# A decoder layer on one core: first attention inputs fetched during the projections, last parts stored by another queue

## The chip, the cores and the metric

One Trainium2 chip, one of its cores. A core has five engines that run their own instruction streams and meet at semaphores: TensorE (PE), VectorE (DVE), ScalarE (ACT), GpSimd (POOL) and SyncE (SP). SP, ACT and POOL can issue DMAs. The metric is the device time of one launch in microseconds, as the median of several runs; lower is better.

## What is computed

A pre-norm decoder layer over 8 sequences of 512 rows of 256 values: causal self attention, cross attention with an additive bias and a mask, and a mixture of 8 experts of which each token takes 2, beside a shared one. The parts around which the change is made, cut from the reference:

```python
def attn(inputs, W_qkv, b_qkv, W_out, b_out):
    x = (inputs @ W_qkv + b_qkv).reshape(Bv, HEADS, Sv, -1)
    q, k, v = jnp.split(x, 3, axis=-1)
    qk = jnp.einsum('bhse,bhte->bhst', q, k) * (2 * HIDDEN) ** (-0.5)
    mask = jnp.triu(jnp.full((Sv, Sv), -jnp.inf), k=1)
    attn = jax.nn.softmax(qk + mask, axis=-1)
    return jnp.einsum('bhst,bhte->bhse', attn, v).reshape(Bv, Sv, -1) @ W_out + b_out

def xattn(query, key, value, adj, mask, ...):      # 16 heads of 16 values
    Q, K, V = heads(query, Wq, bq), heads(key, Wk, bk), heads(value, Wv, bv)
    scores = jnp.einsum('bhqd,bhkd->bhqk', Q, K) / sqrt(D) + adj
    weights = jax.nn.softmax(jnp.where(mask == 0, -jnp.inf, scores), axis=-1)
    return jnp.einsum('bhqk,bhkd->bhqd', weights, V) ... @ Wo.T + bo

x = x + attn(layernorm(x), ...)
x = x + xattn(layernorm(x), ctx, ctx, adj, mask, ...)
x = x + ffn(layernorm(x), ...)
```

## The kernel before

The kernel is a row of stages, each a block of its own: prepare_weights, project_self, attention_causal, project_cross, attention_cross, route, feed_forward. A block ends when every engine has reached its end; then POOL clears the stage's semaphores (L79) and all engines meet once more (L80). Between two blocks nothing overlaps: no engine starts the next stage before the slowest one has ended this one. Stages hand data over in DRAM.

**project_self** goes over the 8 batches b. TensorE multiplies the normalised rows by W_qkv (L381), VectorE adds the bias (L459, L460), SP stores the result to scratch_qkv (L342) and loads the queries and keys of the batch before back in another layout (L348). Each batch gives four units u: TensorE turns one (L394), ScalarE rounds it to bf16 (L421, the high part), VectorE takes the rest (L443), ScalarE rounds that (L423, the middle part), VectorE takes what is left (L448, the low part). POOL stores the three parts of a unit, 384 KB, to scratch_parts (L361) once the low part is there. Products of the three bf16 parts give the scores nearly the precision of float32. `steps` writes batches 0 to 2 out, runs batches 3 to 6 in a loop, and writes out batch 7 and two steps that only split; in step b a batch b is projected and batch b-2 is split.

**attention_causal** works on quads, four heads each, 4 quads a batch. `load_stacks` fetches queries and keys of one quad by 8 DMAs: of each of the two one of 192 KB (L482) and three of 64 KB (L486). SP begins the stage with quads 0 and 1 (16 DMAs), waits until POOL has filled the ones of v (L885), then goes on in this order: v of quads 0 and 1 (L834), quad 2 and its v, quad 3 and its v, and then `put_rows`: three 4 KB DMAs (L842) that put the negated row maxima of a quad, which ScalarE has written to mrow (L1056), as three more rows under the queries. TensorE's first product (L950) waits for quad 0, and its second use of the stacks (L985, L986, L989) waits for the DMAs of put_rows for quad 0. POOL builds constants at the start of the stage: v set to ones (L885), three rows of ones under the keys (L887), a triangle named later (L889, L891).

**project_cross** does the same for the cross attention: SP loads (L1114, L1117, L1120), POOL stores x1, v and the parts (L1143, L1147, L1131). **attention_cross** begins with SP fetching quads 0 and 1 (16 DMAs, L482 and L486) and 8 DMAs of v (L573); its first product is L659, and its softmax is L704 on VectorE and L751 on ScalarE.

Only where the order matters here, in project_self and at the start of attention_causal:

```python
            return run  # project_self: steps 0, 1, 2, then Fori(3, B - 1), then B - 1, B, B + 1
                for q in range(2):
                    load(sp, 0, q)
                sp.wait_ge(ones_done, 1)
                for q in range(NQUAD):
                    if q >= 2:
                        load(sp, 0, q)
                    load_v(sp, 0, q)
                ahead(0, 1)
```

## Time and profile before

| | before |
|---|---|
| median of 3 runs | 1912.55 us (1908.97 to 1914.11) |
| the profiled execution | 1918.79 us, of which its span is 1917.2 us |
| mean granted clock of TensorE, share of full | 0.949 |
| busy: TensorE / VectorE / ScalarE / GpSimd | 1686.3 / 1346.0 / 1033.4 / 595.3 us |
| project_self, from its first DMA to that of the next stage | 18.1 to 181.2 us |
| attention_causal | 181.2 to 537.9 us |
| project_cross | 537.9 to 702.0 us |
| attention_cross | 702.0 to 1248 us |

The profile is of one execution; its times are counted from the start of the span. "Busy" leaves out waiting and the issuing of DMAs. A timeline lists instructions in order of time, with the idle time of their engine before them and what ended it in square brackets; SPq is the queue of SP, where the DMAs are issued, and the length of such a row is the time that SP spent issuing, not that of the transfer. Drains are instructions at the end of a block that wait until an engine has finished what it has under way.

### The profile page before, as it was taken

The numbers are of one execution on the slowest core, as the hardware profiler recorded it, in microseconds if no ns is written. First come the engines' busy times: TensorE is split into PE (matmuls) and PEld (weight loads), VectorE is DVE, ScalarE is ACT, GpSimd is POOL, SyncE is SP. The second block draws the span as 40 slices with busy tenths as digits, with TensorE's granted clock in tenths as the row PEclk, the third lists the DMA queues.
The fourth block names the chain that finished last, engine by engine and source line by source line (L and its number), as shares of the span: only waits on it lengthen the run. The fifth ranks groups of instructions, "written<-read, shape, count | busy, mean of one in ns | idle before, by whom it ended". The sixth has DMA issues, their size and how long they took to land. (4 is left out here: it accounts for less than half of the span.)

```text
span 1917.2 us, 39265 instructions
## 1 busy us (share of the span) xinstructions
PE 1686.3 (88%) x10124; PEld 1020.9 (53%) x10125; DVE 1346.0 (70%) x3882; ACT 1033.4 (54%) x2065; POOL 595.3 (31%) x710
## 2 busy tenths in 40 slices
PE   5883899999979959999999999868579799999998
PEld 3552455555446635555556555457435355555554
DVE  3774777777536759898899989734354388888884
ACT  1332576667735549999999999724322122222221
POOL 0013112221235311132213221055157245555541
PEclk8995899999989979999999999979689899999999
DMA  3998555655366753433443443169413223333334
GB/s 126 263 294 202 97 102 105 111 103 99 56 202 227 233 154 71 96 72 86 99 101 66 101 101 79 33 195 314 146 48 94 63 50 55 55 55 55 57 52 121
DMA packets 357215, 222.35 MB, mean 116 GB/s; under 512 B 219205, under 2 KB 333262, under 8 KB 357070
## 3 DMA queue, kind: packets, MB, share of 16 engines
q1 hardware_dynamic: 328470, 151.73, 31.9%
q0 software_dynamic: 28672, 69.75, 15.5%
q8 instruction: 33, 0.54, 0.1%
q14 instruction: 40, 0.33, 0.1%
HBM read 143.35 MB, written 80.81 MB: 117 GB/s over the span
## 5 line engine op out<-in xcount | busy, mean ns | idle before, releaser
L704 DVE CUSTOM_DVE_ANT_0 xa_neg<-xa_sc,kx_bias 128x512 f32<-128x512 f32 x512 | 337.5, 687 | 63.2 <-PE xa_sc L659 53.6
L751 ACT ACTIVATE xa_prob<-xa_neg,xa_nmax 128x512 f32<-128x512 f32 x512 | 352.3, 722 | 26.9 <-DVE xa_nmax L704 24.1
L669 PE MATMUL xa_ptp<-k_ident,xa_prob 128*128 128x128 f32 x2048 | 313.5, 275 | 3.1 <-ACT xa_prob L751 2.0
L1028 DVE CUSTOM_DVE_ANT_0 sa_neg<-sa_sc,kf_causal 128x128 f32<-128x128 f32 (+3 forms) x512 | 232.2, 488 | 86.1 <-PE sa_sc L950 77.2
L669 PEld LDWEIGHTS xa_ptp<-k_ident,xa_prob 128*128 128x128 f32 x2048 | 250.6, 142 | 65.4 <-issue 20.3
L1824 PE MATMUL ff_hp<-xk_w,ff_xgT 128*128 x576 | 260.8, 596 | 0.0
L1063 ACT ACTIVATE sa_pT<-sa_ring 128x512 f32<-128x512 f32 (+3 forms) x512 | 201.2, 444 | 103.7 <-PE sa_ring L989 95.1
L659 PE MATMUL xa_sc<-xa_ks,xa_qs 96*128 96x512 bf16 x512 | 198.1, 388 | 28.3 <-DMA xa_ks<-scratch_parts 28.2
L737 ACT COPY xa_pT<-xa_ptp 128x512 f32<-128x512 f32 x320 | 183.5, 574 | 0.0
L950 PE MATMUL sa_sc<-sa_ks,sa_qs 96*128 96x128 bf16 (+3 forms) x512 | 154.2, 313 | 19.7 <-DMA sa_ks<-scratch_parts 18.0
L1824 PEld LDWEIGHTS ff_hp<-xk_w,ff_xgT 128*128 128x128 f32 x576 | 104.5, 191 | 104.4 <-issue 104.4
L1897 ACT COPY ff_xgT<-ff_tp 128x256 f32<-128x256 f32 x72 | 26.8, 372 | 225.1 <-PE ff_tp L1803 225.1
L640 POOL DMA_DIRECT2D scratch_o<-xa_o x32 | 24.5, 765 | 394.1 <-DVE xa_o L729 370.3
L1740 POOL DMA_INDIRECT scratch_x<-ff_ysb,ff_tok x72 | 115.0, 1598 | 93.2 <-DVE ff_ysb L2104 84.4
L682 PE MATMUL xa_acc<-xa_pT,xa_v 128*32 128x512 f32 x1024 | 136.6, 608 | 1.3 <-DVE xa_o L729 1.3
L737 DVE COPY xa_pT<-xa_ptp 128x512 f32<-128x512 f32 x192 | 131.6, 686 | 0.2 <-PE xa_ptp L669 0.2
L1767 PE MATMUL ff_hp<-ff_xT,xk_w 128*128 128x512 f32 x256 | 116.5, 613 | 14.8 <-DVE ff_hh L2032 12.7
L2089 DVE TENSOR_TENSOR ff_t<-ff_hp,k_b 128x512 f32<-128x512 f32 x144 | 92.7, 686 | 45.1 <-PE ff_hp L1824 44.6
L659 PEld LDWEIGHTS xa_sc<-xa_ks,xa_qs 96*128 96x128 bf16 x512 | 49.9, 98 | 136.1 <-DVE xa_nmax L704 80.1
L985 PE MATMUL sa_ring<-sa_later,km_identb 128*128 128x128 bf16 x512 | 111.2, 223 | 12.6 <-issue 5.6
L986 PE MATMUL sa_ring<-sa_qs,sa_ks 99*128 99x128 bf16 x512 | 110.2, 221 | 0.0
L1731 POOL DMA_INDIRECT ff_xin<-scratch_xn,ff_row x72 | 72.0, 1000 | 113.6 <-PE ff_tp L1803 80.0
(245 smaller groups left out, 2928.6 us busy)
## 6 DMA issues: line engine op xcount, KB each, us to landing
scratch_qkv<-ps_qkv SPq DMA_DIRECT2D x32, 384.0 KB, 3.1
scratch_parts<-ps_parts POOLq DMA_DIRECT2D x32, 384.0 KB, 3.8
scratch_parts<-pc_parts POOLq DMA_DIRECT2D x32, 384.0 KB, 2.7
ps_src<-scratch_qkv SPq DMA_DIRECT2D x64, 128.0 KB, 4.3
kx_mask<-in_mask_Bx1xSxS_ik_dram SPq DMA_DIRECT2D x8, 1024.0 KB, 8.0
rt_raw<-in_L_ffn_w_dram SPq DMA_DIRECT2D x16, 512.0 KB
sa_qs<-scratch_parts SPq DMA_DIRECT2D x32, 192.0 KB, 2.9
sa_qs<-scratch_parts SPq DMA_DIRECT2D x96, 64.0 KB, 2.7
```

The source lines that it names most:

```text
L659: nc.tensor.matmul(sc[:, bank_of(j)], qs[:, q % 2, h, t * P:(t + 1) * P], ks[:, q % 2, h], start=True, stop=True).then_inc(sc_done, 1)
L669: last = nc.tensor.transpose(ptp[:, i % NPT, kt * P:(kt + 1) * P], prob[:, i % NP_, kt * P:(kt + 1) * P], k["ident"][:])
L682: last = nc.tensor.matmul(acc[32 * h:32 * h + 32], v[:, pq % 2, h, kt, :], pT[:, pq % 2, h, :, kt, :], start=kt == 0, stop=kt == TT - 1, t ...
L704: nc.vector.tensor_tensor_reduce(out=neg[:, j % NA], in0=sc[:, bank_of(j)], in1=bias[:, t], scale=-1.0, scalar=HUGE, op0=ALU.add, op1=ALU. ...
L737: copy(pT[:, iq % 2, ih, it].rearrange("p a s -> p (a s)"), ptp[:, i % NPT]).then_inc(sem, 1)
L751: nc.scalar.activation(prob[:, j % NP_], neg[:, j % NA], ACT.Exp, bias=nmax[:, j % NM:j % NM + 1], scale=-1.0).then_inc(prob_done, 1)
L950: nc.tensor.matmul(sc[:, j % NSC, 0:W], qs[0:DEPTH, q, h, t * P:(t + 1) * P], ks[0:DEPTH, q, h, 0:W], start=True, stop=True).then_inc(sc_d ...
L1028: nc.vector.tensor_tensor_reduce(out=neg[:, j % NSC, 0:W], in0=sc[:, j % NSC, 0:W], in1=k["causal"][:, t, 0:W], scale=-1.0, scalar=HUGE, o ...
L1063: nc.scalar.activation(pT[:, iq % 2, h, kt, kt * P:S], st[jj][:, kt * P:S], ACT.Exp).then_inc(exp_done, 1)
L1740: pool.indirect_dma_start(scratch["x2"], bass.IndirectOffsetOnAxis(ap=tok[:, m:m + 1], axis=0), ysb[:, m % R], None, compute_op=ALU.add).t ...
L1767: last = nc.tensor.matmul(hp[:, u % 2, m], k["w13"][:, NE, m, c_, i * P:(i + 1) * P], xT[:, n % 2, c_], start=c_ == 0, stop=c_ == DK - 1)
L1824: last = nc.tensor.matmul(hp[:, qq % 2, n], xgT[:, qq, c_], of_expert(k["w13"], e)[:, n, c_], start=c_ == 0, stop=c_ == DK - 1)
```

## The change

Four things:

1. The stacks of queries and keys, v, the constants and their semaphores are now allocated before the projections, by `hold_stacks`, and handed to both stages ("held"; their names begin with hs for the causal and hx for the cross attention).
2. In project_self ScalarE issues the 8 DMAs of quad 0 of batch 0 before step 6 and the 8 of quad 1 before step 7. For that step 6 is written out, and the loop runs over 3 to 5. POOL builds the constants at the start of project_self.
3. In project_cross SP, after its last loads, issues the 16 DMAs of quads 0 and 1 and the 8 of v.
4. In both projections the parts of batch 7 are stored by SP, which then waits for them; POOL stores those of batches 0 to 6.

```diff
@@ project_self
-                with eng.Fori(3, B - 1) as b:
+                with eng.Fori(3, B - 2) as b:
                     step(eng, b, True, True, True)
+                if between:
+                    between(eng, 0)
+                step(eng, B - 2, True, True, True)
+                if between:
+                    between(eng, 1)
                 step(eng, B - 1, True, True, False)
...
                 steps(sp_step)(sp)
 
+                for u in range(U):
+                    sp.wait_ge(lo_done, (B - 1) * U + u + 1)
+                    sp.dma_start(scratch["parts"][B - 1, u % 2, (u // 2) * P:(u // 2 + 1) * P], parts[:, u]
+                                 ).then_inc(last_out, 16)
+                sp.wait_ge(last_out, 16 * U)
...
-                over_batches(pool, batch)
+                make_constants(pool)
+                over_batches(pool, batch, B - 1)
                 for u in range(U):
-                    pool.wait_ge(parts_out[u], 16 * B)
+                    pool.wait_ge(parts_out[u], 16 * (B - 1))
...
+            def prefetch(act, q):
+                if q == 0:
+                    for u in range(U):
+                        act.wait_ge(parts_out[u], 16)
+                load_causal(act, scratch, held, 0, q)
...
-                steps(act_step)(act)
+                steps(act_step, prefetch)(act)
@@ attention_causal
-                for q in range(2):
-                    load(sp, 0, q)
-                sp.wait_ge(ones_done, 1)
+                sp.wait_ge(held["ones_done"], 1)
@@ project_cross
+                for u in range(U):
+                    sp.wait_ge(parts_out[u], 16)
+                for q in range(2):
+                    load_cross(sp, scratch, held, 0, q)
+                sp.wait_ge(v_out, 16)
+                sp.wait_ge(held["ones_done"], 1)
+                for q in range(2):
+                    load_cross_v(sp, scratch, held, 0, q)
+                for u in range(U):
+                    which, g = UNIT[u]
+                    sp.wait_ge(lo_done, (B - 1) * U + u + 1)
+                    sp.dma_start(scratch["parts"][B - 1, which, g * P:(g + 1) * P], parts[:, u]).then_inc(last_out, 16)
+                sp.wait_ge(last_out, 16 * U)
...
             def store_parts(pool, b, u):
                 which, g = UNIT[u]
+                if isinstance(b, int) and b == B - 1:
+                    return
@@ attention_cross
-                for q in range(2):
-                    load_quad(sp, 0, q)
-                sp.wait_ge(ones_done, 1)
                 loads(sp, 0, True)
```

ScalarE in project_self, before the change, behind the loop over the steps 3 to 6 (`parts` holds the bf16 parts, `up` a turned unit, `rest` what remains of it):

```order
L318 COMPARE_AND_BRANCH
L421 CAST ps_parts<-ps_up 128x512
L423 CAST ps_parts<-ps_rest 128x512
L421 CAST ps_parts<-ps_up 128x512
L423 CAST ps_parts<-ps_rest 128x512
```

and with it, behind the loop over the steps 3 to 5:

```order
L319 COMPARE_AND_BRANCH
L525 DMA hs_qs<-scratch_parts 48x4x512
L529 DMA hs_qs<-scratch_parts 16x4x512 x3
L525 DMA hs_ks<-scratch_parts 48x4x512
L529 DMA hs_ks<-scratch_parts 16x4x512 x3
L445 CAST ps_parts<-ps_up 128x512
L447 CAST ps_parts<-ps_rest 128x512
L445 CAST ps_parts<-ps_up 128x512
L447 CAST ps_parts<-ps_rest 128x512
L252 ACTIVATE ps_sd<-ps_mv,ke_eps 128x4
```

The eight DMAs of quad 0 stand between the last cast of step 5 and the first of step 6; the same eight for quad 1 stand ahead of step 7.

SP at the end of project_self and the start of attention_causal, before:

```order
L348 DMA ps_src<-scratch_qkv 128x8x32 x12
L325 UNCONDITIONAL_BRANCH
L845 UNCONDITIONAL_BRANCH
L482 DMA sa_qs<-scratch_parts 48x4x512
L486 DMA sa_qs<-scratch_parts 16x4x512 x3
L482 DMA sa_ks<-scratch_parts 48x4x512
L486 DMA sa_ks<-scratch_parts 16x4x512 x3
L482 DMA sa_qs<-scratch_parts 48x4x512
L486 DMA sa_qs<-scratch_parts 16x4x512 x3
L482 DMA sa_ks<-scratch_parts 48x4x512
L486 DMA sa_ks<-scratch_parts 16x4x512 x3
L834 DMA sa_v<-scratch_qkv 128x16x16 x2
```

and now:

```order
L354 DMA ps_src<-scratch_qkv 128x8x32 x12
L364 DMA scratch_parts<-ps_parts 128x1536 x4
L331 UNCONDITIONAL_BRANCH
L895 UNCONDITIONAL_BRANCH
L814 DMA hs_v<-scratch_qkv 128x16x16 x2
L525 DMA hs_qs<-scratch_parts 48x4x512
L529 DMA hs_qs<-scratch_parts 16x4x512 x3
L525 DMA hs_ks<-scratch_parts 48x4x512
L529 DMA hs_ks<-scratch_parts 16x4x512 x3
L814 DMA hs_v<-scratch_qkv 128x16x16
```

The four stores of batch 7 now stand on SP ahead of the block's end, and the 16 DMAs of quads 0 and 1 no longer stand behind it: v of quads 0 and 1 comes first, then quad 2.

SP at the end of project_cross and the start of attention_cross, now (before, the block's end stood ahead of the first of these rows, and the four stores were POOL's):

```order
L525 DMA hx_qs<-scratch_parts 48x4x512
L529 DMA hx_qs<-scratch_parts 16x4x512 x3
L525 DMA hx_ks<-scratch_parts 48x4x512
L529 DMA hx_ks<-scratch_parts 16x4x512 x3
L544 DMA hx_v<-scratch_v 128x4x16 x8
L1178 DMA scratch_parts<-pc_parts 128x1536 x4
L1147 UNCONDITIONAL_BRANCH
L651 UNCONDITIONAL_BRANCH
L635 DMA kx_mask<-in_mask_Bx1xSxS_ik_dram 128x4x512
```

The fetch of quads 0 and 1 (the first four rows twice in the program) and of v stands before the block's end, and behind it SP begins with the mask of the next batch. On POOL, three of the seven block ends (those of project_cross, attention_cross and route) now clear their semaphores by two instructions instead of one.

## Rows read from the trace of the kernel before

**Rows 1.** Timeline (start us, length us, engine, line, operation), projections to causal attention.

```profile
173.01 0.69 DVE L448 TENSOR_TENSOR ps_parts<-ps_rest,ps_parts 128x512 bf16<-128x512 f32 x1 [0.68 <-ACT ps_parts L423]
174.44 0.54 POOL L361 DMA_DIRECT2D scratch_parts<-ps_parts  x1 [1.44 <-DVE ps_parts L448]
181.23 0.34 SPq L482 DMA_DIRECT2D sa_qs<-scratch_parts  x1
...
187.29 1.38 SPq L486 DMA_DIRECT2D sa_ks<-scratch_parts  x3
187.84 8.76 PE L950 MATMUL sa_sc<-sa_ks,sa_qs 96*128 96x128 bf16 x23 [17.98 <-DMA sa_ks<-scratch_parts]
```

**Rows 2.** POOL's drains at block ends by line: length ns min/median/max, start us.

```profile
L325 POOLq DRAIN  x1: 2683/2683/2683, 177.3 to 177.3; - x1
...
L829 POOLq DRAIN  x1: 393/393/393, 536.6 to 536.6; - x1
...
L1108 POOLq DRAIN  x1: 3986/3986/3986, 697.2 to 697.2; - x1
```

**Rows 3.** DMA issues of the page: KB each, median us to landing.

```profile
scratch_qkv<-ps_qkv SPq DMA_DIRECT2D x32, 384.0 KB, 3.1
scratch_parts<-ps_parts POOLq DMA_DIRECT2D x32, 384.0 KB, 3.8
```

**Rows 4.** Timeline, first 20 us of attention_causal.

```profile
188.71 2.70 SPq L834 DMA_DIRECT2D sa_v<-scratch_qkv  x2
...
197.68 0.57 ACT L1056 CAST sa_mrow<-sa_ring 12x512 bf16<-12x512 f32 x1 [24.69 <-PE sa_ring L959]
...
202.45 10.55 SPq L842 DMA_DIRECT2D sa_qs<-sa_mrow  x4
...
206.97 0.26 PE L985 MATMUL sa_ring<-sa_later,km_identb 128*128 128x128 bf16 x1 [5.48 <-issue]
```

**Rows 5.** Timeline, end of project_cross and start of attention_cross.

```profile
691.83 1.46 DVE L1276 TENSOR_TENSOR pc_parts<-pc_rest,pc_parts 128x512 bf16<-128x512 f32 x2
...
693.89 0.54 POOL L1131 DMA_DIRECT2D scratch_parts<-pc_parts  x1 [0.23 <-issue]
701.98 0.34 SPq L482 DMA_DIRECT2D xa_qs<-scratch_parts  x1
...
701.99 1.28 ACT L751 ACT_TABLE_LOAD   x1 [9.43 <-PEq L80]
...
708.41 2.14 PE L659 MATMUL xa_sc<-xa_ks,xa_qs 96*128 96x512 bf16 x4 [18.59 <-DMA xa_ks<-scratch_parts]
```

**Rows 6.** SP's last loads in project_cross, and POOL's last store of v.

```profile
660.59 0.37 SPq L1120 DMA_DIRECT2D pc_cx<-in_ctx_dram  x1
...
683.97 1.41 DVE L1296 TENSOR_TENSOR pc_v<-pc_vp,km_bv 128x256 f32<-128x256 f32 x4
```

**Rows 7.** Clearing semaphores at block ends, all seven: length ns min/median/max.

```profile
L79 POOLq EVENT_SEMAPHORE_RANGE_CLEAR  x7: 93/196/308, 17.7 to 1916.6; - x7
```

**Rows 8.** Timeline around steps 5 to 7 of project_self.

```profile
120.05 4.04 SPq L348 DMA_DIRECT2D ps_src<-scratch_qkv  x4
...
121.28 0.62 ACT L423 CAST ps_parts<-ps_rest 128x512 bf16<-128x512 f32 x1 [0.76 <-DVE ps_rest L443]
...
123.58 0.59 ACT L421 CAST ps_parts<-ps_up 128x512 bf16<-128x512 f32 x1 [1.69 <-PE ps_up L394]
...
126.09 0.69 DVE L459 TENSOR_TENSOR ps_qkv<-ps_acc,kf_bqkv 128x512 f32<-128x512 f32 x1 [1.20 <-PE ps_acc L381]
...
137.40 0.62 ACT L423 CAST ps_parts<-ps_rest 128x512 bf16<-128x512 f32 x1 [0.76 <-DVE ps_rest L443]
...
139.56 0.59 ACT L421 CAST ps_parts<-ps_up 128x512 bf16<-128x512 f32 x1 [1.54 <-PE ps_up L394]
...
142.14 0.69 DVE L459 TENSOR_TENSOR ps_qkv<-ps_acc,kf_bqkv 128x512 f32<-128x512 f32 x1 [1.27 <-PE ps_acc L381]
```

**Rows 9.** Windows: busy us (instructions) of PE, PEld, DVE, ACT, POOL; PEclk, DMA share.

```profile
120.00:130.00 10.00, 9.84 (x38) 6.45 (x39) 6.39 (x13) 3.55 (x7) 1.62 (x3) 1.00 1.05 303
```

115 lines of the change are left out of this document (66 added, 49 removed).

## The prediction

> **What bounds the kernel now.** I read the page's groups first: what ended the idle time before the first products of the two attentions is a DMA of keys. Then the timeline around the two places where a projection ends and an attention begins. At the first one [rows 1] VectorE finishes the last low part at 173.70 (173.01 + 0.69), and the next product of TensorE starts at 187.84: 14.1 us in which no engine computes. At the second [rows 5] the last low part is there at 693.29 and TensorE starts at 708.41: 15.1 us. The reader is to see that each gap is a chain of four: POOL's store, a drain, the meeting of the engines, SP's fetch. Nothing overlaps a block's end, so every microsecond taken out of such a chain is a microsecond of the total, whichever engine bounds the stages beside it. The chain of waits by itself shows only the last stages and doesn't help here.
>
> The drain is easily overlooked, since it isn't counted as busy. POOL's drain lasts 2.68 us at the end of project_self, 3.99 us at the end of project_cross, but 0.39 us at the end of attention_causal, where POOL's last store is small and lies further back [rows 2]. It begins when the store has landed (177.3 and 697.2) and ends 5.5 us (180.0 - 174.44) and 7.3 us (701.2 - 693.89) after POOL's last issue. I read it as: POOL is still busy with its own large DMA for some microseconds after the data has landed.
>
> **Term 1, the store at the end of project_self.** Before: ready 173.70, issued by POOL 174.44, landed about 177.1, drained 180.0, SP's first instruction of the next block 181.23 [rows 1, 2]. Now SP issues it. SP follows VectorE's end at once, where POOL took 0.74. The transfer: over this stage the same 384 KB take a median of 3.1 us from SP and 3.8 us from POOL [rows 3]; at this quiet end POOL's had landed within 2.86 us (177.3 - 174.44), and for SP's I take 2.6 (bounds 2.0 and 3.8). So it lands at 173.75 + 2.6 = 176.35. POOL's last store is then the last one of batch 6, ten microseconds earlier, and its drain of at most 3.99 us is over long before. With 0.2 us for SP's own end and the 1.23 us from the end of the drain to SP's first instruction (181.23 - 180.0), the next block starts at 177.8: **3.4 us earlier** (bounds 0.7, if a drain of this length stays, and 4.0).
>
> **Term 2, the start of attention_causal.** The obvious price is 187.84 - 181.23 = 6.6 us. But TensorE's first product isn't what sets the pace here. TensorE stands still again for 5.48 us until 206.97 [rows 4], and what it waits for is put_rows: ScalarE has written mrow by 198.25, but SP reaches these DMAs only at 202.45, since the loads of v and of quads 2 and 3 are ahead of them. From 188.71, where SP is done with quads 0 and 1, to 206.97 are 18.26 us. Now SP begins the block where it stood at 188.71. So the product at 206.97 comes 18.3 instead of 25.7 us after the block's start: **7.5 us earlier**. TensorE reaches this point 13.7 us after the start (its 13.65 us before the stall, nothing ahead of them), so 4.6 us of the stall stay. The lower bound is the 6.6 of the first product. The upper bound: if SP's loads behind an empty queue take no more than the pitch of 0.46 us of [rows 1] (20 DMAs in 9.4 instead of 13.7 us), put_rows waits for mrow alone (10.4 us after the start) and ends about 14.6 after it: 11.1. I take 7.5, since the long issues there (2.70 us for two loads of v) follow the loads of v, which stay.
>
> **Term 3, the store at the end of project_cross.** Ready 693.29; by SP it would land at 693.33 + 2.6 = 695.95, and with 0.2 and the 0.8 us from the drain's end (701.2) to 701.98 the next block starts at 696.9: **5.0 us earlier** [rows 2, 5]. The next one late would be POOL: its last DMA is now the store of v, ready at 685.38 [rows 6], issued near 686.1 after the same 0.74, landed by 691 even if that takes 5 us, drained by 695.0 even at 3.99. That is 1.0 us before SP, so a longer drain would cut the gain; bounds 2.5 and 5.5.
>
> **Term 4, the start of attention_cross.** 708.41 - 701.98 = 6.43, of which 0.1 stays: **6.3 us earlier**. What could be late next: ScalarE's table load, 1.28 us from the block's start [rows 5], but ahead of its first exponential stand 0.1 us, a product (2.14 / 4 = 0.54) and a pass of VectorE (1.46 / 2 = 0.73): 1.37 us, so it is still covered, by 0.1 us. v is in place as well. TensorE starts at the lower clock either way: its pause shrinks from 18.6 to about 7 us.
>
> Sum of the gains: 3.4 + 7.5 + 5.0 + 6.3 = 22.2 us.
>
> **Term 5, what the fetch costs in project_self.** No row shows ScalarE issuing a DMA. The nearest is SP issuing the same ones at 0.46 us each (1.38 for 3 [rows 1]): 8 take 3.8 us. ScalarE is in order, so behind them stand the casts of the step, behind these VectorE's rest and the bias add of the next tile, behind that TensorE, which has two buffers. Before step 6 ScalarE is free at 121.90 and wanted at 123.58 [rows 8]: with the DMAs it comes at 125.7, 2.1 us late. VectorE waited 1.20 us at 126.09 for TensorE, so 0.9 arrive there, and VectorE has one more short wait, for x, ahead of the products of step 7: some 0.3 us remain. Before step 7 it is free at 138.02, wanted at 139.56, and comes at 141.8: 2.2 late, against 1.27 us of waiting at 142.14 and shorter waits in the two tiles behind: 0 to 0.5. So the lower bound is 0.3 us.
>
> The upper bound is set by what else is under way. SP at that time issues the loads of src, and takes 4.04 us for four, 1.0 each instead of 0.46 [rows 8], and the 16 DMA engines are busy 1.05 times over in that stretch [rows 9]. If ScalarE's issues and SP's take turns, those of step 6 end up to 4 us later, and x, which is loaded behind src, is late by about as much: 0.3 + 4. Step 7: up to 3.5 with the slack counted. I take 2.0 and 0.5, **2.5 us** together (bounds 0.3 and 8), nearer the low end since the DMAs carry 1.5 MB in rows of 1 KB while SP's long issues are of src's 128-byte rows.
>
> The Trainium skill speaks against this part: Perfetto Trace Analysis, DMA Instruction — HWDGE, says that the descriptor generator is one block shared by the issuing sequencers, and that an instruction first waits for its lock; DMA: Bandwidth & Descriptors, Issuing engines are not separate DMA queues, says that another issuing engine saves only issue time. By this rule ScalarE would take turns with SP; no row here shows two such queues at once.
>
> **Edits that cost nothing or little.** POOL's constants move to the start of project_self, where POOL has no other work until the first low part, two steps later. SP in project_cross is idle from 660.96 on [rows 6] until the first part of batch 7; its 24 DMAs take at most 24 x 0.54 = 13 us, to 674, and the first store is due about when v is made, 684. They queue behind the last loads, so they delay none of them. Three more clears at 0.196 us [rows 7]: **0.5 us**. Step 6 written out instead of looped: nothing on the path.
>
> **Sum.** 22.2 - 2.5 - 0.5 = 19.2 us. Against the profiled execution, 1918.79 us, that is 1899.6; its span would be 1898.0. The median of the runs shown, 1912.55, is 6.2 us lower than that execution, and the forecast for it is 1912.55 - 19.2 = **1893.4 us**.
>
> **Rivals.**
> A. *The drain stays.* If POOL's drain, or a like wait on SP, is there at every end of such a block, terms 1 and 3 shrink to the 0.7 and 1.0 us by which SP issues and ends earlier. For it: the two long drains stand in the only stages that store parts. Against it: 0.39 us in [rows 2], with a POOL store in that stage too. Gain 22.2 - 6.7 - 3.0 = 12.5: 1900.
> B. *ScalarE's issues are stuck behind SP's.* If each of the 16 waits for one of SP's long issues, it takes 1.5 us, 8 take 11.8. ScalarE is 10.1 us late in step 6 and 10.3 in step 7, less some 3 us of slack: 17.4 in all. Net gain 22.2 - 17.4 - 0.5 = 4.3: 1908, within what can't be told from no change. Against it: SP has long issues in only about half of these stretches.
> [...]
> D. *SP's queue is faster without the 16 loads ahead*: 3.6 us more in term 2, 1890; inside the forecast's range.
> That the change doesn't do what it says I exclude: the order of instructions shows the DMAs moved.
>
> **How the numbers follow.** Forecast (with D) 0.78, A 0.08, B 0.08, C 0.04, others 0.02. The bounds of the terms make 1886 to 1899 for the forecast itself; the runs of the kernel before spread by 5 us, and with A inside the range is 1885 to 1902. A measurement of this kernel can tell about 0.3% (5.7 us) from no change. Faster: the forecast, A and a part of B, 0.88. Same: most of B and others, 0.07. Slower: C and a rest, 0.05.
>
> **What would show it.** The first instruction of attention_causal 3 to 4 us after SP's last store lands and TensorE's first product at once behind it, a POOL drain that ends before SP's; a stall ahead of the first L985 product of still about 4 to 5 us; in the cross stage TensorE's pause down from 18.6 to about 7 us; in steps 6 and 7 eight issues on ScalarE of about 0.46 us each and the step at 16 to 18 us. The forecast is wrong if these issues are 1 us or more, if the steps grow by more than 3 us each, or if a drain of 3 us follows SP's store.

## The result, and the profile after

The changed kernel takes 1901.92 us (median; 1898.75 to 1908.12), the kernel before, timed beside it, 1914.11 us (1908.96 to 1920.58). The ratio is 0.9946 with a 95% interval of 0.9931 to 0.996: 10.4 us less (7.7 to 13.2). Forecast were 19.2 us less. The ratio times the 1912.55 us from which the forecast started is 1902.2 us, where 1893.4 was forecast with a range of 1885 to 1902. The profiled execution took 1900.26 us (span 1898.7), where the one of before took 1918.79. The direction and three of the five terms were right, the size was not.

Lengths of the stages, each from SP's first DMA of one block to that of the next (the last one to the end of the span), in us, as means over four executions of each kernel (the profiled ones of this result, and those of the experiments below that repeat them):

| stage | before (lowest to highest) | changed (lowest to highest) | difference | forecast |
|---|---|---|---|---|
| to project_self | 18.3 | 18.1 | -0.2 | 0 |
| project_self | 163.7 (162.9 to 165.3) | 168.7 (166.9 to 169.9) | +5.0 | -0.9 |
| attention_causal | 356.5 (355.9 to 356.9) | 348.4 (346.7 to 350.1) | -8.1 | -7.5 |
| project_cross | 164.4 (164.1 to 164.9) | 159.9 (159.2 to 161.0) | -4.5 | -5.0 |
| attention_cross | 544.1 (542.3 to 546.1) | 539.9 (536.7 to 543.4) | -4.3 | -6.3 |
| route | 125.5 (121.0 to 128.4) | 127.1 (125.0 to 129.1) | +1.6 | 0 |
| feed_forward | 541.5 | 541.7 | +0.2 | 0 |

The differences add up to -10.4 us. Two thirds of what is missing, 5.9 of 8.8 us, is in project_self, where the fetch is put in. (The forecast of -0.9 there is 2.5 of term 5 less 3.4 of term 1; the 0.5 us of clears belong to no one stage.)

**The end of project_self** in the changed kernel, a timeline (start us, length us, engine, line, operation), to be held against [rows 1]:

```profile
182.29 0.69 DVE L478 TENSOR_TENSOR ps_parts<-ps_rest,ps_parts 128x512 bf16<-128x512 f32 x1 [0.68 <-ACT ps_parts L447]
186.36 1.49 SPq L814 DMA_DIRECT2D hs_v<-scratch_qkv  x2
...
186.56 1.23 PE L989 MATMUL sa_sc<-hs_ks,hs_qs 96*128 96x128 bf16 x4 [7.58 <-PEq L80]
```

The last low part is ready at 182.98, the next block starts at 186.36: 3.38 us, where it was 7.53 (173.70 to 181.23). TensorE starts 0.2 us later, where it was 6.6. The same two ends of POOL by its drains, against [rows 2]:

```profile
L331 POOLq DRAIN  x1: 2357/2357/2357, 178.1 to 178.1; - x1
...
L1147 POOLq DRAIN  x1: 3653/3653/3653, 684.8 to 684.8; - x1
```

The drains are nearly as long as before (2.36 and 3.65 us, where they were 2.68 and 3.99), but they lie at 178.1 and 684.8, behind POOL's own last store, and are over at 180.5 and 688.5, before SP's last store has landed. So they cost nothing any more.

**The start of attention_causal**, a timeline against [rows 4]:

```profile
187.90 1.34 SPq L525 DMA_DIRECT2D hs_qs<-scratch_parts  x1
...
198.72 10.73 SPq L892 DMA_DIRECT2D hs_qs<-sa_mrow  x6
```

```profile
196.39 0.57 ACT L1095 CAST sa_mrow<-sa_ring 12x512 bf16<-12x512 f32 x1 [14.13 <-PE sa_ring L998]
```

```profile
202.31 0.26 PE L1024 MATMUL sa_ring<-hs_later,km_identb 128*128 128x128 bf16 x1 [2.11 <-issue]
```

mrow is written by 196.96, SP reaches put_rows at 198.72, TensorE goes on at 202.31 after a stall of 2.1 us. That is 15.95 us after the block's start; before it was 25.74. Over four executions each it is 16.0 to 17.5 (mean 16.8) where it was 25.1 to 25.7 (mean 25.5).

**The change of blocks in the cross half**, a timeline against [rows 5]:

```profile
687.07 1.46 DVE L1332 TENSOR_TENSOR pc_parts<-pc_rest,pc_parts 128x512 bf16<-128x512 f32 x2
...
687.78 1.11 SPq L1178 DMA_DIRECT2D scratch_parts<-pc_parts  x2
...
692.24 0.39 SPq L635 DMA_DIRECT2D kx_mask<-in_mask_Bx1xSxS_ik_dram  x1
692.24 1.28 ACT L794 ACT_TABLE_LOAD   x1 [4.44 <-PEq L80]
...
692.43 2.14 PE L702 MATMUL xa_sc<-hx_ks,hx_qs 96*128 96x512 bf16 x4 [7.38 <-PEq L80]
```

From the last low part (688.53) to the next block 3.7 us instead of 8.7, and from there to the first product 0.2 us instead of 6.4. TensorE's pause is 7.4 us instead of 18.6.

**Inside project_self** two things were not foreseen. The first is at its start (VectorE, then POOL, in the changed kernel):

```profile
24.15 3.73 DVE L260 TENSOR_SCALAR ps_xn<-ps_x,ps_mv,ps_rstd 128x256 f32<-128x256 f32 x4
```

```profile
17.90 1.80 POOL L372 MEMSET hs_v<- 128x2048 f32 x1 [12.80 <-POOLq L80]
19.76 6.92 POOL L374 MEMSET hs_ks<- 3x8192 bf16 x1
```

Before, the same four instructions took 1.38 us, about 0.4 each. Now the first alone takes 2.68 us and ends at 26.83, just behind POOL's long memset (26.68), as if it had waited for it; the fourth ends at 27.88. The first product of the stage comes 12.2 us after the stage's start instead of 10.0.

The second is the fetch. Steps 6 and 7 in the changed kernel, ScalarE, SP, then VectorE, to be held against [rows 8]:

```profile
123.83 0.40 ACTq L525 DMA_DIRECT2D hs_qs<-scratch_parts  x1
124.25 2.05 ACTq L529 DMA_DIRECT2D hs_qs<-scratch_parts  x3
126.33 0.45 ACTq L525 DMA_DIRECT2D hs_ks<-scratch_parts  x1
126.80 2.04 ACTq L529 DMA_DIRECT2D hs_ks<-scratch_parts  x3
128.94 0.59 ACT L445 CAST ps_parts<-ps_up 128x512 bf16<-128x512 f32 x1 [4.78 <-issue]
```

```profile
126.93 3.57 SPq L334 DMA_DIRECT2D ps_x<-in_x_dram  x4
130.84 0.82 SPq L348 DMA_DIRECT2D scratch_qkv<-ps_qkv  x2
131.71 7.08 SPq L354 DMA_DIRECT2D ps_src<-scratch_qkv  x4
```

```profile
135.63 1.41 DVE L241 BATCH_NORM_STATS2 ps_stats<-ps_x 128x6 f32<-128x256 f32 x4 [3.25 <-DMA ps_x<-in_x_dram]
```

ScalarE's eight issues take 5.0 us (0.62 each). Behind them, SP's four loads of src take 7.08 us to issue where 4.04 were read before, and VectorE waits 3.25 us for x. From the first product of step 6 to that of step 7 it was 16.0 us before (15.8 to 16.7 in four executions); it is 20.8 to 21.9 now. The prediction's own sign of being wrong, a step that grows by more than 3 us, is there. From the first product of the stage to the last low part it was 146.2 us (145.4 to 147.8) and is 153.2 (151.3 to 154.4): **7.0 us for the fetch**, where 2.5 were forecast, and 2.2 for the constants, where 0 was.

Three causes could be behind the 7 us, and the profile alone doesn't tell them apart: ScalarE's order (behind its issues it stands idle for 4.8 us ahead of the cast at 128.94, where it was 1.7, though the unit was turned by 126.3); the issue, if ScalarE's and SP's issues take turns; or the DMA engines themselves.

### The profile page after: what moved, and what is told of

Its sections match the earlier page's. It is cut to its first block and busy times, and to the rows that moved or that the text cites. A ratio compares the mean times of both kernels' runs of the same rounds, so it can differ in the third digit from the quotient of the medians.

```text
span 1898.7 us, 39185 instructions
## 1 busy us (share of the span) xinstructions
PE 1684.1 (89%) x10124; PEld 1017.6 (54%) x10125; DVE 1345.4 (71%) x3882; ACT 1032.9 (54%) x2065; POOL 591.8 (31%) x702
## 3 DMA queue, kind: packets, MB, share of 16 engines
q10 hardware_dynamic: 1792, 1.57, 0.4%
## 5 line engine op out<-in xcount | busy, mean ns | idle before, releaser
L794 ACT ACTIVATE xa_prob<-xa_neg,xa_nmax 128x512 f32<-128x512 f32 x512 | 352.3, 722 | 20.8 <-DVE xa_nmax L747 17.7
L712 PEld LDWEIGHTS xa_ptp<-k_ident,xa_prob 128*128 128x128 f32 x2048 | 250.4, 142 | 65.1 <-issue 20.2
L702 PE MATMUL xa_sc<-hx_ks,hx_qs 96*128 96x512 bf16 x512 | 197.9, 387 | 17.5 <-DMA hx_ks<-scratch_parts 10.0
L989 PE MATMUL sa_sc<-hs_ks,hs_qs 96*128 96x128 bf16 (+3 forms) x512 | 154.2, 314 | 9.5 <-PEq L80 7.6
L725 PE MATMUL xa_acc<-xa_pT,hx_v 128*32 128x512 f32 x1024 | 135.7, 604 | 1.3 <-DVE xa_o L772 1.3
L1024 PE MATMUL sa_ring<-hs_later,km_identb 128*128 128x128 bf16 x512 | 111.1, 223 | 8.7 <-issue 2.3
L702 PEld LDWEIGHTS xa_sc<-hx_ks,hx_qs 96*128 96x128 bf16 x512 | 49.9, 98 | 124.6 <-DVE xa_nmax L747 82.4
L1025 PE MATMUL sa_ring<-hs_qs,hs_ks 99*128 99x128 bf16 x512 | 110.1, 221 | 0.0
```

The lines of the kernel that those rows point to most:

```text
L702: nc.tensor.matmul(sc[:, bank_of(j)], qs[:, q % 2, h, t * P:(t + 1) * P], ks[:, q % 2, h], start=True, stop=True).then_inc(sc_done, 1)
L712: last = nc.tensor.transpose(ptp[:, i % NPT, kt * P:(kt + 1) * P], prob[:, i % NP_, kt * P:(kt + 1) * P], k["ident"][:])
L725: last = nc.tensor.matmul(acc[32 * h:32 * h + 32], v[:, pq % 2, h, kt, :], pT[:, pq % 2, h, :, kt, :], start=kt == 0, stop=kt == TT - 1, t ...
L794: nc.scalar.activation(prob[:, j % NP_], neg[:, j % NA], ACT.Exp, bias=nmax[:, j % NM:j % NM + 1], scale=-1.0).then_inc(prob_done, 1)
L989: nc.tensor.matmul(sc[:, j % NSC, 0:W], qs[0:DEPTH, q, h, t * P:(t + 1) * P], ks[0:DEPTH, q, h, 0:W], start=True, stop=True).then_inc(sc_d ...
```

## The experiments

Stage lengths below are of one profiled execution each. "Changed" stands for the changed kernel.

| kernel | median us | ratio to before, 95% | project_self | attention_causal | project_cross | attention_cross |
|---|---|---|---|---|---|---|
| changed | 1901.92 | 0.9946 (0.9931 to 0.996) | 168.5 | 346.7 | 159.2 | 539.0 |
| late fetch by SP | 1903.43 | 0.995 (0.9933 to 0.9966) | 166.2 | 347.6 | 159.2 | 539.0 |
| the same, ScalarE delayed | 1902.12 | 0.9935 (0.9915 to 0.9955) | 167.8 | 348.5 | 159.1 | 541.0 |
| the same, traffic by POOL | 1906.58 | 0.9966 (0.9951 to 0.9981) | 169.4 | 350.1 | 160.3 | 537.0 |
| constants late | 1904.06 | 0.9941 (0.9918 to 0.9964) | 166.8 | 348.2 | 159.8 | 537.6 |
| late fetch woven in | 1901.23 | 0.9941 (0.9923 to 0.9959) | 167.3 | 350.9 | 159.9 | 536.7 |
| stores only | 1910.29 | 0.9978 (0.9961 to 0.9996) | 159.9 | 358.6 | 160.8 | 547.5 |
| cross half | 1904.08 | 0.9952 (0.9936 to 0.9967) | 163.5 | 355.9 | 159.7 | 535.1 |
| traffic doubled | 1912.62 | 1.0006 (0.9987 to 1.0026) | 177.0 | 349.5 | 160.3 | 536.9 |
| fetch split | 1898.63 | 0.9926 (0.9902 to 0.9951) | 161.0 | 350.4 | 160.0 | 537.1 |
| fetch split, again | 1898.69 | 0.9907 (0.9886 to 0.9929) | 161.9 | 351.5 | 160.2 | 537.3 |
| two queues at the start | 1902.95 | 0.9942 (0.9923 to 0.9962) | 159.6 | 358.7 | 159.9 | 538.6 |

### Is it the fetch in steps 6 and 7? Late fetch by SP

```
-                steps(act_step, prefetch)(act)
+                steps(act_step)(act)
...
                 steps(sp_step)(sp)
 
+                for u in range(U):
+                    sp.wait_ge(parts_out[u], 16)
+                for q in range(2):
+                    load_causal(sp, scratch, held, 0, q)
                 for u in range(U):
                     sp.wait_ge(lo_done, (B - 1) * U + u + 1)
```

> The changed kernel, but ScalarE issues none of the 16 loads in steps 6 and 7 of project_self: SP issues them after its last loads of src, ahead of its last four stores. In the changed kernel step 6 took 20.8 us from first product to first product (16.0 before) and the rest of the stage 2.3 us more than before. If those 7 us are the price of the fetch in steps 6 and 7, whichever way it works, step 6 is 16.0 to 16.5 us here, project_self 161 to 162 us instead of 168.5, and the kernel 7 us faster than the changed one: about 1895. If they are an effect of the steps being written out instead of looped, or of something else, step 6 stays at 20 us and the time at 1902.

Measured: step 6 is 16.5 us again, so it is the fetch and not the writing out of the steps. But project_self is 166.2 us and not 161 to 162, and the time is no better. A good part of what was saved in the steps came back at the end: from the first product to the last low part are 148.0 us, still more than in most executions of the kernel before (145.4 to 147.8), and behind the last low part 5.9 instead of 3.4, since SP has the 16 loads in front of its stores, as its timeline shows:

```profile
154.41 14.03 SPq L354 DMA_DIRECT2D ps_src<-scratch_qkv  x12
...
176.23 1.37 SPq L533 DMA_DIRECT2D hs_ks<-scratch_parts  x3
177.64 2.49 SPq L368 DMA_DIRECT2D scratch_parts<-ps_parts  x4
```

### ScalarE's delay alone

The kernel above, and in the two places eight idle copies on ScalarE:

```
+            def idle_copies(act, q):
+                for n in range(8):
+                    nc.scalar.copy(dummy[:, 1], dummy[:, 0]).then_inc(dummy_done, 1)
+                    act.wait_ge(dummy_done, q * 8 + n + 1)
...
-                steps(act_step)(act)
+                steps(act_step, idle_copies)(act)
```

> As the kernel in which SP issues the 16 loads late, but at the two places where the changed kernel's ScalarE issued eight loads, ScalarE now makes eight idle copies of 128x384, each waited for, some 4 to 5 us in each place: ScalarE's delay alone, with no DMA traffic. Theory 1 (the price is what the fetch does to SP's loads of src and x, through the shared issue and the DMA engines): x is on time, ScalarE's delay is taken up by the slack for all but about 1 to 3 us per place, step 6 is 17 to 19 us. Theory 2 (the price is ScalarE's order: casts, VectorE's rests and the next products stand behind the issues): step 6 is 20 to 21 us as in the changed kernel and the kernel about 7 us slower than with the late fetch.

Measured, ScalarE's timeline in step 6:

```profile
127.07 4.31 ACT L456 COPY ps_dummy<-ps_dummy 128x384 f32<-128x384 f32 x8
```

ScalarE is held up by 4.3 us in each place, nearly what the issues took (5.0), and step 6 is 16.6 us; theory 1, which holds, had expected 17 to 19. From the first product to the last low part are 149.5 us; three kernels with a late fetch and without the delay have 147.8, 148.0 and 149.7. The delay costs 0 to 1.7 us in all, and nothing in the time. Theory 2 has fallen: the slack of ScalarE and VectorE takes up nearly all of it.

### The traffic alone

The late fetch, and POOL, whose DMAs go by another queue, fetches the same 16 blocks in steps 6 and 7 (SP repeats them later, when POOL's have landed; the waits are left out here):

```
-                over_batches(pool, batch, B - 1)
+                batch(0)
+                with pool.Fori(1, 4) as b:
+                    batch(b)
+                fetch(pool, 0)
+                batch(4)
+                fetch(pool, 1)
+                with pool.Fori(5, B - 1) as b:
+                    batch(b)
```

> As the kernel in which SP issues the 16 loads late, but POOL issues the same 16 loads a first time in steps 6 and 7 (SP repeats them later): the traffic of the fetch at its old place, without ScalarE's delay and without the queues that ScalarE and SP issue to. Theory 1 in the form that the DMA engines are what is short: SP's loads of src and x come late again, step 6 or 7 is 3 to 5 us longer than with the late fetch, and the time about 1900. Theory 1 in the form that the issue itself is shared between SP and ScalarE, and theory 2: steps stay within 1 us of those with the late fetch, and the time within 2 us of it. POOL itself may be late with its stores of parts, but has two steps of slack.

Measured: step 6 is 20.3 us, though neither ScalarE nor SP issues anything more there. The median is 3.2 us above that with the late fetch alone, but the two intervals overlap (0.9951 to 0.9981, 0.9933 to 0.9966), so the step says more than the time (about 1900 was expected). VectorE waits for x again:

```profile
134.69 1.41 DVE L241 BATCH_NORM_STATS2 ps_stats<-ps_x 128x6 f32<-128x256 f32 x4 [4.30 <-DMA ps_x<-in_x_dram]
```

So the traffic does it, issued by POOL as by ScalarE. The time that the four loads of x in step 6 take to land says the same (the DMA view of about 120 to 150 us: transfer, KB each, median us from issue to landing), in this order: before; ScalarE delayed; traffic by POOL; changed:

```profile
ps_x<-in_x_dram SPq DMA_DIRECT2D x4, 128.0 KB, 2.6
```

```profile
ps_x<-in_x_dram SPq DMA_DIRECT2D x4, 128.0 KB, 3.1
```

```profile
ps_x<-in_x_dram SPq DMA_DIRECT2D x4, 128.0 KB, 5.3
```

```profile
ps_x<-in_x_dram SPq DMA_DIRECT2D x4, 128.0 KB, 5.7
```

And the share says why. Windows of the kernel before (the last three columns are TensorE's granted clock, the mean busy share of the 16 DMA engines, GB/s), then the queues of the changed kernel from 120 to 137 us (packets, MB, share of 16 engines; q1 is SP's, q0 POOL's, q10 ScalarE's):

```profile
92.00:108.00 16.00, 13.48 (x56) 8.56 (x55) 11.86 (x29) 5.91 (x11) 2.16 (x4) 1.00 1.08 292
...
124.00:140.00 16.00, 13.84 (x57) 8.76 (x56) 12.25 (x30) 6.01 (x12) 2.14 (x4) 1.00 1.09 295
```

```profile
q1 hardware_dynamic: 6703, 2.79, 66.4%
q0 software_dynamic: 272, 1.36, 22.2%
q10 hardware_dynamic: 896, 0.79, 20.2%
```

The share adds up the times of all packets over 16 engines and can pass 1, so it says that the engines are full, not by how much. They are full in these steps before anything is added, and SP's queue alone had 76 to 84% of them. Quad 0's fetch takes 20.2% of 17 us, 3.4 us of all 16 engines; two quads take 6.9. The stage is longer by 7.0.

### The traffic doubled

The changed kernel, and POOL fetches the same 16 blocks as well, into the places of quads 2 and 3 (its loops are written out as above):

```
+                def fetch(pool, q):
+                    if q == 0:
+                        for u in range(U):
+                            pool.wait_ge(parts_out[u], 16)
+                    load_stacks(pool, scratch["parts"], 0, q, q + 2, ((held["qs"], Q_SLOTS, fetched), (held["ks"], K_SLOTS, fetched)))
```

> The changed kernel, and beside ScalarE's fetch POOL fetches the same 16 blocks a second time in steps 6 and 7, into the places of quads 2 and 3: the traffic doubled, ScalarE's delay unchanged. If the 16 DMA engines are the bound there, the further 6.9 us of all 16 engines come on top one for one: project_self 173 to 176 us instead of 167 to 168.5, and the time about 1909. If what costs is ScalarE's delay or turns taken in issuing between ScalarE and SP, project_self stays within 1.5 us of 167.7 and the time at 1902 to 1903.

Measured: step 6 takes 26.2 us, project_self 177.0, 8.3 more than the changed kernel's mean (7.0 more than its longest execution), and the kernel is 10.7 us slower, back at the time before; both are somewhat beyond the expectation. Its x takes 10.7 us to land; the second row is the window of step 6 (TensorE's granted clock, DMA share and GB/s at its end):

```profile
ps_x<-in_x_dram SPq DMA_DIRECT2D x4, 128.0 KB, 10.7
```

```profile
121.70:147.90 26.20, 15.44 (x56) 9.44 (x56) 12.11 (x29) 5.84 (x12) 6.52 (x12) 0.87 1.01 242
```

The second fetch costs as much as the first and somewhat more. A fixed rate of bytes, of the memory for instance, isn't the bound: the rate falls from 295 to 242 GB/s here, while the engines' share stays at 1.01. With that I take it as shown that traffic added to steps 6 and 7 comes out as time, about one for one in the engines' time; that the 16 DMA engines are the bound of the other steps from 3 on as well is read from their share alone. The Trainium skill has the rule in DMA: Bandwidth & Descriptors, Issuing engines are not separate DMA queues: DMAs of all issuing engines run on the same 16 DMA engines and interleave. The traces agree: in step 6 the fetch by ScalarE costs 4.7 to 5.8 us and that by POOL 4.3.

### The constants

```
             def _(pool):
+                pool.wait_ge(xn_done, TT)
                 make_constants(pool)
```

> The changed kernel, but POOL makes the constants (a memset of v, one of ones in ks, the mask later) only after VectorE has written the first normalised tiles. In the changed kernel VectorE's four TENSOR_SCALAR of these tiles took 3.73 us instead of 1.38 beside POOL's memset, and the first product came 2.2 us later after the stage's start. If the memset alone does that, the first product is back at 10.0 us after the start and the kernel 2.2 us faster, 1899.7. If POOL's memset holds up VectorE wherever it stands, the 2 us come back in steps 0 and 1 and the time stays at 1902.

Measured, VectorE, then POOL:

```profile
24.38 1.38 DVE L260 TENSOR_SCALAR ps_xn<-ps_x,ps_mv,ps_rstd 128x256 f32<-128x256 f32 x4
```

```profile
25.82 1.80 POOL L372 MEMSET hs_v<- 128x2048 f32 x1 [20.73 <-DVE ps_xn L260]
27.69 6.92 POOL L374 MEMSET hs_ks<- 3x8192 bf16 x1
```

The four instructions take 1.38 us again, the first product comes at 10.2 instead of 12.2 us after the stage's start, and the 9 us of memsets behind them hold up nobody: project_self is 166.8 us. In the timed runs 2 us don't show (1904.06, with an interval of 9 us). The Trainium skill's SBUF — State Buffer, Who interferes with whom, says that VectorE's tensor_scalar can enter a mode that takes a port pair shared with GpSimd, and that the later of the two then waits for the whole instruction of the other. The trace agrees in its shape: the first of the four is 2683 ns long and the others 395 to 485, so one waited and the rest ran as before.

### The late fetch, woven between the stores

The first late fetch, with the loads in two places and the constants late:

```
...
                 for u in range(U):
+                    if u % 2 == 0:
+                        load_causal(sp, scratch, held, 0, u // 2)
                     sp.wait_ge(lo_done, (B - 1) * U + u + 1)
```

> The changed kernel with three edits in project_self: no fetch by ScalarE; SP issues quad 0's eight loads after its last loads of src, then the stores of the last parts 0 and 1, then quad 1's eight loads, then the stores of parts 2 and 3; POOL makes the constants after the first normalised tiles. Theory now: the 16 DMA engines bound steps 3 to 7 of project_self (their share of busy time is 0.98 to 1.09 there before the change), so that the fetch, 6.9 us of all 16 engines, lengthens these steps by itself; behind the last loads of src they have room. Then project_self is 162 to 163 us instead of 168.5 (steps as before, end 3.4 to 4.5 us behind the last low part, where the late fetch in front of all four stores left 5.9), and the kernel 5 to 6 us faster than the changed one, 1896 to 1898. Rival: the DMA engines are busy there as well, so the fetch costs 4 us or more at the end, and the time is 1900 or more.

Measured: the expectation was wrong. 7.6 us behind the last low part instead of 3.4 to 4.5, and 1901.23 us. SP issues the last two stores at 179.83, 1.5 us behind the last low part, and quad 1's loads lie directly ahead of them. That both quads together find no room behind the last loads of src I only argue from that; the kernel with one quad there, below, fits it.

### SP's stores alone

The kernel before, with SP's last four stores in both projections and POOL's loops one batch shorter:

```
+                for u in range(U):
+                    sp.wait_ge(lo_done, (B - 1) * U + u + 1)
+                    sp.dma_start(scratch["parts"][B - 1, u % 2, (u // 2) * P:(u // 2 + 1) * P], parts[:, u]
+                                 ).then_inc(last_out, 16)
+                sp.wait_ge(last_out, 16 * U)
...
-                over_batches(pool, batch)
+                over_batches(pool, batch, B - 1)
```

> The kernel before with one part of the change: SP instead of POOL stores the last four parts at the ends of project_self and project_cross; nothing is fetched ahead. If POOL's long drains (2.7 and 4.0 us) belong to POOL's own last large store, the ends shorten by 3.4 and 5.0 us as in the prediction (4.1 and about 5 in the changed kernel) and the time is 1914.5 - 8.4 = 1906. If the drains stay wherever the store is issued, they shorten by 0.7 and 1.0 us, and the time is 1913.

Measured: project_self 159.9 us (163.7), project_cross 160.8 (164.4): 7.4 us in two stages; the ratio gives 4.2 us with an interval of 0.8 to 7.5, where 8.4 were expected. In this one execution attention_causal and attention_cross are 1.7 and 1.5 us longer than in any of the kernel before (358.6 and 547.5), which could be a part of the rest. The drains are still there, at 170.0 and 690.8 us and 2.36 and 3.66 us long, but SP's store ends after them:

```profile
L326 POOLq DRAIN  x1: 2357/2357/2357, 170.0 to 170.0; - x1
...
L1115 POOLq DRAIN  x1: 3659/3659/3659, 690.8 to 690.8; - x1
```

Rival A has fallen: the long drain belongs to POOL's own DMAs, and SP's stores bring none with them. But it isn't the last large store that makes it long. In every block of these kernels in which POOL issues only stores of whole 384 or 512 KB, or the fetch beside them, its length goes with the number of DMAs that POOL issued in the block: 16 (route) 1.36 us, 28 and 32 (project_self) 2.36 and 2.68, 44 and 48 (project_cross) 3.65 and 3.99. With the traffic by POOL, project_self has the same 28 stores and beside them 16 loads, which had all landed 25 us before, and the drain is that of 44 DMAs. Route in the kernel before, then project_self with the traffic by POOL:

```profile
L1353 POOLq DRAIN  x1: 1364/1364/1364, 1358.3 to 1358.3; - x1
```

```profile
L332 POOLq DRAIN  x1: 3658/3658/3658, 178.9 to 178.9; - x1
```

That is 83 to 85 ns for each DMA at all five counts. It doesn't hold for the attention stages, where POOL issues 32 stores of 128 KB and the drains last 0.39 and 0.23 us, nor for feed_forward with 208 DMAs of other kinds and 4.46 us; why is open. Each of these drains begins 0.2 to 0.3 us after POOL's last DMA has landed.

### The cross half alone

project_self and attention_causal of the kernel before, the rest of the changed one.

```
-                    project_self(nc, w, k, scratch, held)
-                    attention_causal(nc, w, k, scratch, held)
+                    project_self(nc, w, k, scratch)
+                    attention_causal(nc, w, k, scratch)
```

> The cross half of the change alone: project_self and attention_causal as before, project_cross and attention_cross as changed. If that half does what its two terms said, project_cross is 159 to 160 us and attention_cross 537 to 541 (before: 164.1, 164.1 and 546.1, 545.4), 11.3 us less by the terms, and the time 1902 to 1903. Then the causal half of the change brings almost nothing net (its gains of 3.4 and 7.5 us eaten by the fetch and the constants). Rival: part of attention_cross's gain comes from the causal half (another placement in memory, the clock); then attention_cross is 542 or more here and the time 1907.

Measured: 1904.08 us, a ratio of 0.9952 where the whole change has 0.9946. By the medians nearly all of the measured gain is in the cross half (the intervals overlap, so a few microseconds in the causal half aren't excluded). attention_cross is 535.1 us, so its gain needs nothing of the causal half. The causal half takes 8.1 us from attention_causal and 4.1 from the end of project_self, and gives 9.2 back in project_self: 3 us on the stages, nothing that the timed runs can show.

### The fetch split

No fetch by ScalarE in project_self; SP fetches quad 0 alone behind its last loads of src; ScalarE fetches quad 1 first thing in attention_causal, where it waits for work anyway; the constants late.

```
+                for u in range(U):
+                    sp.wait_ge(parts_out[u], 16)
+                load_causal(sp, scratch, held, 0, 0)
...
-            block.scalar(steps(act_steps))
+            @block.scalar
+            def _(act):
+                load_causal(act, scratch, held, 0, 1)
+                steps(act_steps)(act)
```

> The changed kernel with late constants, quad 0 alone fetched ahead (by SP behind its last loads of src), and quad 1 fetched by ScalarE as the first thing in attention_causal, where it waits for work. The theory that DMA time, not issue, is what the fetch costs in project_self: half the traffic leaves half of the 3.8 us by which the late fetch of both quads held up the last stores, so project_self is 161 to 163 us (167.7 in the changed kernel); attention_causal as in the changed kernel, 347 to 350, since ScalarE waits 4 us there anyway and quad 1 is wanted some 7 us in. Time about 1897. Rival: with three queues at the start of attention_causal, quad 1 comes late or put_rows is held up by 3 us or more, and the time is 1900 or more.

> The kernel that fetches quad 0 behind SP's last loads of src and quad 1 by ScalarE at the start of attention_causal, timed beside the changed kernel on one chip. Its first traces had project_self at 161.0 us (168.4 in the changed kernel) and attention_causal at 350.4 (348.3): 5.3 us less. If it is the DMA engines' time in steps 6 and 7 that the changed kernel loses, it is 4 to 6 us faster than the changed kernel here, and project_self again 160 to 163. If the gain of the first trace was a difference between executions, the two medians are within 1.5 us.

> The changed kernel, timed beside the kernel with the fetch split: 1902 to 1904 us, project_self 166.5 to 170.

Measured: 1898.63 and 1898.69 us. In the second comparison, side by side on one chip, the changed kernel had 1905.83 us (ratio 0.9956, 0.9934 to 0.9977) against 0.9907 (0.9886 to 0.9929). It is the fastest kernel here, faster than both, by some 7 us in that comparison and 3 us by the medians of the first ones. project_self is 161.0 and 161.9 us, with 3.38 us behind the last low part: behind the last loads of src one quad delays nothing at the end. From the first product to the last low part are 147.8 and 148.4 us, so that it may still cost 1 to 2 us there. attention_causal is 350.4 and 351.5, up to 3 us more than in the changed kernel, for the reason that the rival named: quad 1 comes late, and put_rows as well.

```profile
187.78 2.16 PE L993 MATMUL sa_sc<-hs_ks,hs_qs 96*128 96x128 bf16 x7 [2.52 <-DMA hs_ks<-scratch_parts]
...
197.76 0.26 PE L1028 MATMUL sa_ring<-hs_later,km_identb 128*128 128x128 bf16 x1 [3.46 <-issue]
```

TensorE passes this place 18.9 us after the block's start (20.1 in the second trace), the changed kernel 16.0 to 17.5.

### Two queues at the start

No causal keys and queries ahead; at the start SP loads the queries of quads 0 and 1, ScalarE their keys.

```
+            def _(act):
+                for q in range(2):
+                    load_which(act, scratch, held, q, 1)
+                steps(act_steps)(act)
...
+                for q in range(2):
+                    load_which(sp, scratch, held, q, 0)
                 sp.wait_ge(held["ones_done"], 1)
```

> The changed kernel with late constants and no causal keys and queries fetched ahead at all: SP loads the queries of quads 0 and 1 at the start of attention_causal, ScalarE at the same time their keys. Project_self then is as with SP's stores alone, 160 us. At the start of attention_causal a single queue took 6.6 us to the first product; two queues should take 4.5, and put_rows is 3.7 us earlier in SP's row than before: attention_causal 352 to 354 (348.5 with the fetch ahead, 356.5 before). Sum of both stages 512 to 514 against 516.2 of the changed kernel, so the time is 1899 to 1901. If the issue is shared between the two engines so that two queues are no faster than one, the first product comes at 6.6 us and attention_causal is 355 or more: 1902.

Measured: project_self 159.6 us as expected, but attention_causal 358.7, more than with one queue (356.5). SP, then TensorE:

```profile
177.74 0.34 SPq L810 DMA_DIRECT2D hs_qs<-scratch_parts  x1
...
181.44 7.99 SPq L825 DMA_DIRECT2D hs_v<-scratch_qkv  x2
```

```profile
185.36 4.89 PE L1002 MATMUL sa_sc<-hs_ks,hs_qs 96*128 96x128 bf16 x14 [15.13 <-DMA hs_ks<-scratch_parts]
```

The first product comes 7.6 us after the start instead of 6.1 to 6.6, although all 16 loads are issued 3.8 us after it instead of 7.5. That quad 0's loads now share the DMA engines with quad 1's, and wait for each other, fits this, but I only argue it. The rival's outcome was right and slightly too kind.

### Further executions of both kernels

The stages of two executions added up to 5 us more gain than the timed runs. So both were profiled again.

> The kernel before, once more, for the stage lengths of a second execution. If the 2.8 us that the route stage was shorter in the changed kernel's execution is a difference between executions, the route stage of this execution is anywhere between 125 and 134 us, as in the four kernels run so far, none of which changes it (128.5, 130.3, 131.4, 133.9). Project_self, with no such spread, is within 1 us of 163.1.

> The changed kernel, once more. Project_self is within 1 us of 168.5 if the 5.3 us it grew by are the change's; attention_causal within 1.5 us of 346.7 to 348; the route stage anywhere between 125 and 134 us.

> The kernel before, a third execution for stage lengths. If the two executions looked at so far (1918.8 and 1916.2 us, against a median of 1913.5) were long by chance, this one is nearer to 1913.5, and the missing microseconds are in attention_cross (546.1, 545.4) or in the route stage (128.4, 125.0), where the executions of all kernels differ most. If the stages have the same lengths within 1 us each, the profile is longer than the timed runs for this kernel and not for the changed one, and the difference between them is overstated by the traces.

> The kernel before, a fourth execution; as for the third. Project_self between 163 and 166 us, project_cross 164 to 165, attention_causal 355.5 to 357.5; what differs is attention_cross or route.

> The changed kernel, a third execution. Project_self 166.5 to 169, attention_causal 346.5 to 349, project_cross 159 to 160.5, attention_cross 536 to 540; the route stage 124 to 134.

Measured, in this order: 1916.17, 1901.66, 1909.5, 1918.16 and 1915.19 us. What differs between executions of one kernel is the route stage (121.0 to 128.4 before) and attention_cross (542.3 to 546.1; 536.7 to 543.4 in the changed kernel), and with the route stage goes TensorE's granted clock. Windows of the route stage: the third execution of the kernel before, and the third of the changed kernel:

```profile
1245.96:1366.96 121.00, 88.15 (x564) 77.98 (x564) 42.35 (x121) 45.71 (x95) 58.69 (x83) 0.87 0.73 242
```

```profile
1242.65:1371.75 129.10, 95.03 (x564) 84.74 (x564) 43.94 (x121) 45.73 (x95) 58.72 (x83) 0.80 0.69 227
```

The same 564 products take 88 us at a mean clock of 0.87 and 95 at 0.80; the other engines' work is the same. Over four executions each, the stages give -10.4 us, as the timed runs do; since single executions of one kernel differ by 9 to 15 us, so close a match is luck. project_self was longer in the changed kernel in all four (166.9 to 169.9 against 162.9 to 165.3); the first expectation for the kernel before, within 1 us of 163.1, was missed with 165.3. Other expectations for single executions were missed as well: project_self 166.9 in the second of the changed kernel (within 1 us of 168.5), and in the third project_self 169.9, attention_causal 350.1, project_cross 161.0 and attention_cross 543.4, each beyond what was expected. The changed kernel timed again took 1905.83 us, where 1902 to 1904 was expected.

## Why the prediction was wrong

**Term 1** (3.4): right; 4.15 us measured (7.53 to 3.38), the same within 0.02 us in four executions of each. The upper bound was 4.0. The reading behind it, that POOL is busy with its own large DMA after the data has landed, was wrong: the drain goes with the number of POOL's DMAs in the block, and was out of the way for another reason than its store's size.

**Term 2** (7.5): right; 8.1 us in the stage, 8.7 at the place itself. The place where it was read, the stall ahead of put_rows, was the right one, and rival D was partly true: SP reached put_rows 12.4 us after where it stood at 188.71 before, not 13.7, and the stall was 2.1 instead of 4.6 us.

**Term 3** (5.0): right; 4.5 us in the stage, and 5.0 at its end (8.69 to 3.73). POOL's drain ended at 688.5, well before the end of the stage, as worked out.

**Term 4** (6.3): the mechanism is right, TensorE's first product stands 0.2 us behind the block's start and not 6.4. The stage is 4.3 us shorter over four executions each, 6.5 if all kernels of this study with the same code of these two stages are taken together (fourteen executions, mean 538.3; five without it, 544.8). The spread of a single one is up to 3 us.

**Term 5** (2.5): this step failed, mis-sized: 7.0 us. It lies inside the bounds that the prediction gave (0.3 to 8), but the value was taken near the wrong end. The working followed ScalarE's order through the slack of the engines, and that part was right: ScalarE's delay by itself costs 0 to 1.7 us. The busy share of the DMA engines, 1.05 in [rows 9], was read only as a possible hold-up of issues. It was the bound: what is added is paid in the engines' time, 6.9 us for 16 loads. That price stood in the trace of the kernel before, which issues these same 16 loads at the start of attention_causal. SP's queue there, from 181.2 to 188.7 us:

```profile
q1 hardware_dynamic: 1394, 1.23, 82.8%
```

1.23 MB took 82.8% of 7.5 us, 6.2 us of all 16 engines, so the fetch's 1.57 MB take 7.9 by this estimate. The rate of [rows 9], 303 GB/s, gives 5.2 us and is too kind, since it goes by bytes and these loads take more of the engines' time for each.

**"Edits that cost nothing", the constants** (0): this step failed; 2.2 us. The argument was that POOL has nothing else to do; it didn't ask which engine is on the path beside it and what the two share.

**The rivals.** A fell. B was not it, though step 6 grew by 4.7 to 5.8 us: ScalarE's issues took 0.62 us each, not 1.5. TensorE's clock was no large part of it either: around steps 6 and 7 it was granted its lower level (1.2 GHz) for 3.4 to 6.8 us at a time in four executions. That the DMA engines are the bound was missing among the rivals, and with it the case in which the causal half brings nothing.

**The bounds.** The range for the forecast itself, 1886 to 1899, isn't the sum of the bounds. At the fast end they make 1886, but at the slow end the gains are 0.7 + 6.6 + 2.5 + 6.3 = 16.1 us, less 8 and 0.5, which is 1905; 1899 takes term 5 alone at its bound.

The Trainium skill's warning in the prediction, that another issuing engine saves issue time only, was the right one of the two pages cited; what the fetch would cost had to be priced as traffic and not as turns of issuing. Turns there may have been, 0.62 us an issue instead of 0.46, but ScalarE's delay costs next to nothing.

**What stays open.** Why the doubled traffic costs 8.3 and not 6.9 us, what sets the length of POOL's drains in the other stages, and why one of steps 3 to 7 takes some 2 us more in about half of the executions of any kernel here. Whether loads of src in longer rows would make room in project_self wasn't tried.

## What to carry to other kernels

Before moving transfers forward into a stage that "has time", read the busy share of the DMA engines in exactly those steps: near 1, price the fetch by the engines' time that the same loads take where they stand now (here 7.9 us by estimate, 7.0 measured), whichever of the engines tried here issues it, and put it where the share is lower, even if only half of it fits. A stage's end is worth looking at by each engine's drain: where POOL's last store ends the block, its drain follows the landing (here 2.7 and 4.0 us), and the last stores are better issued by SP. A memset on POOL is free only while VectorE isn't on the path beside it.
